# Reordering a two-layer audio tower's unit pipeline: AV split around the cross copy, u3 turned at the top of the step, half an FFN moved, and v's bias as a matmul

### What does this kernel compute?

```python
h = tok_ref(x, ...)                       # three patch convolutions, mean, + pos: 32 x 235 tokens of 128
h = h + ssm_ref(layernorm(h), ...)        # state space model over the 235 tokens
h = h + ffn_ref(layernorm(h), ...)        # one expert per sequence, y = gate * (x @ W_sel + b_sel)

# layer 1 attention, with x = layernorm(h)
q = relu(x @ Wq.T + bq); k = relu(x @ Wk.T + bk)
v = x @ Wv.T + bv;       a = sigmoid(x @ Wa.T + ba)
def step(carry, inp):
    s, z = carry
    s = a_t[:, :, None] * s + k_t[:, :, None] * v_t[:, None, :]
    z = a_t * z + k_t
    return (s, z), einsum('bi,bij->bj', q_t, s) / (sum(q_t * z) + EPS)
h = h + scan(step, ...)

# layer 1 FFN: each token to one of 16 experts, with a capacity; out = kept expert rows or x, by the route's probability
h = h + switch_ffn_ref(layernorm(h), switch_w, switch_b, expert_w, expert_b)
```

### What was edited?

Six things are moved or rewritten, all in `second` and what feeds it:

- AV: the four matmuls that need no cross block run first, and the two that do run after the cross copy.
- u3 of unit w is turned (transposed by PE and copied by ScalarE) at the top of the next step, behind AV, instead of at the end of its own; the cross block goes into `bk[6]`, the bank that it shares with the turned u3.
- The FFN of a unit's first sequence runs one step earlier, between levels 32 and 64; the weights are scaled a step earlier, at the end of GpSimd's body.
- ScalarE's order: u3 copy, h copies, half of plain, sigmoid of a, q, layer norm 4, k, the other half of plain, layer norm 3.
- The bias of v is written into PSUM by one matmul per half, as the sum of three bf16 parts made once by `bias_parts`, ahead of the v matmuls; ScalarE copies v out, where VectorE added the bias.
- VectorE computes the shift of layer norm 3 ahead of the routing steps `logit`, `merge` and `top`.

```diff
@@ -152,6 +152,8 @@
         wv = sb("wv", [P, P])
         wvx = sb("wvx", [P, VX])
         bvx = sb("bvx", [P, VX])
+        bvr = sb("bvr", [P, 2, VX])
+        bvp = sb("bvp", [P, TPB, VX], BF16)
         u3 = [sb(f"u3{i}", [P, BU, LP]) for i in range(2)]
         q = [sb(f"q{i}", [P, BU, LP]) for i in range(2)]
         k = [sb(f"k{i}", [P, BU, LP]) for i in range(2)]
...
@@ -420,8 +423,6 @@
                     pool.tensor_tensor(h2c[vp][:, :, :], v[vp][:, :, P + E + 1:VX],
                                        std3[vp][:, :].rearrange("p (m o) -> p m o", o=1).to_broadcast([P, NT, E]),
                                        ALU.mult).then_inc(s["h2c_ready"], 1)
-                if live(u + 1):
-                    scale_weights(u + 1)
                 if live(z):
 
                     need(pool, "ranks", z + 1)
...
@@ -453,10 +454,13 @@
                             out=slots, out_offset=bass.IndirectOffsetOnAxis(ap=slot[zp][:, m:m + 1], axis=0),
                             in_=pay[zp][:, m, :], in_offset=None, bounds_check=last_slot, oob_is_err=False)\
                             .then_inc(s[f"sent{zp}"], 16)
+                if live(u + 2):
+                    scale_weights(u + 2)
 
             pool.wait_ge(s["prefilled"], 16 * FILLS)
             last_slot = pool.to_reg(E * CAP - 1)
             scale_weights(0)
+            scale_weights(1)
             for u in range(U + 4):
                 body(u, u % 2)
 
...
@@ -654,24 +658,31 @@
                 if live(y):
                     need(pe, "near_placed", y * 4 + 4)
                     need(pe, "far_placed", y * 3 + 3)
-                    need(pe, "cross_placed", y + 1)
                     need(pe, "v_ready", y + 1)
                     F = P + E + 1
                     for b in range(BU):
                         pe.matmul(far_ps[:, b, 0:F], attn[:, b, 0, :], v[yp][:, b * TPB, 0:F], start=True, stop=True)
-                        pe.matmul(far_ps[:, b, F:2 * F], attn[:, b, 1, :], v[yp][:, b * TPB, 0:F],
+                        pe.matmul(far_ps[:, b, F:2 * F], attn[:, b, 2, :], v[yp][:, b * TPB + 1, 0:F],
                                   start=True, stop=False)
-                        mm = pe.matmul(far_ps[:, b, F:2 * F], attn[:, b, 2, :], v[yp][:, b * TPB + 1, 0:F],
+                    need(pe, "cross_placed", y + 1)
+                    for b in range(BU):
+                        mm = pe.matmul(far_ps[:, b, F:2 * F], attn[:, b, 1, :], v[yp][:, b * TPB, 0:F],
                                        start=False, stop=True)
                     mm.then_inc(s["av"], 1)
+                if live(w):
+                    need(pe, "u3_normed", w + 1)
+                    for m in range(NT):
+                        mm = pe.transpose(bk[6][:, m * P:(m + 1) * P], u3t[:, m, :], const("ident"))
+                    mm.then_inc(s["u3T"], 1)
+                level(1, 2)
+                if u == 0:
+                    expert_ffn(0, 0)
+                if live(u):
+                    expert_ffn(u, 1)
                 if live(w):
                     need(pe, "u3_ready", w + 1)
                     need(pe, "v_ready", w)
                     projection(2, 0, "a_mm")
-                level(1, 2)
-                if live(u):
-                    expert_ffn(u, 0)
-                    expert_ffn(u, 1)
                 level(2, 4)
                 if live(w):
                     projection(0, 1, "q_mm")
...
@@ -682,17 +693,23 @@
                 level(4, 16)
                 if live(w):
                     need(pe, "q_ready", w + 1)
+                    need(pe, "bias_parts", 1)
                     for half in (1, 0):
                         if half == 0:
                             need(pe, "k_ready", w + 1)
+                        pe.matmul(bk[half][:, 0:TPB * VX], ones_bf[:, :], bvp[:, :, :].rearrange("p t f -> p (t f)"),
+                                  start=True, stop=False, skip_group_check=True)
                         for t in range(TPB):
                             mm = pe.matmul(bk[half][:, t * VX:(t + 1) * VX],
-                                           u3[wp][:, half, t * TILE:(t + 1) * TILE], wvx[:, :], start=True, stop=True)
+                                           u3[wp][:, half, t * TILE:(t + 1) * TILE], wvx[:, :],
+                                           start=False, stop=(t == TPB - 1), skip_group_check=True)
                     mm.then_inc(s["v_mm"], 1)
                 if live(v_):
                     need(pe, "far_placed", v_ * 3)
                     need(pe, "h3", v_)
                 level(5, 32)
+                if live(u + 1):
+                    expert_ffn(u + 1, 0)
                 level(6, 64)
                 if live(y):
                     need(pe, "onehot_ready", y + 1)
...
@@ -721,16 +738,12 @@
                         near_level(1, b, kw, qs[wp]).then_inc(s["lv1"], 1)
                 if live(v_):
                     need(pe, "grown", v_ * LV + 7)
+                    if live(w):
+                        need(pe, "u3_ready", w + 1)
                     for b in range(BU):
-                        mm = pe.matmul(far_ps[:, 1, b * P:(b + 1) * P], kf[:, b * LP:b * LP + TILE],
+                        mm = pe.matmul(bk[6][:, b * P:(b + 1) * P], kf[:, b * LP:b * LP + TILE],
                                        qs[vp][:, b * LP + TILE:(b + 1) * LP], start=True, stop=True)
                     mm.then_inc(s["lv128"], 1)
-                if live(u):
-                    need(pe, "u3_normed", u + 1)
-                    need(pe, "u3_ready", u)
-                    for m in range(NT):
-                        mm = pe.transpose(bk[6][:, m * P:(m + 1) * P], u3t[:, m, :], const("ident"))
-                    mm.then_inc(s["u3T"], 1)
 
             stages(first, second)
 
...
@@ -841,19 +854,8 @@
                 wp, zp = 1 - par, par
                 if live(w):
                     act.preload_act_table_set(SIGMOID)
-                    need(act, "a_mm", w + 1)
-                    act.activation(a[wp][:, :, 0:L], two(bk[0][:, 0:W]), ACT.Sigmoid, bias=cols[:, 8:9])\
-                       .then_inc(s["a_ready"], 1)
-                    act.preload_act_table_set(LN_EXP)
-                if live(z):
-                    need(act, "prob_ready", z + 1)
-                    if live(z, 2):
-                        dma_slot(act, "plain_out", z, zp)
-                    for m in range(NT):
-                        pl = act.activation(plain[zp][:, m, :], pay[zp][:, m, 0:P], ACT.Identity,
-                                            scale=r0["gain"][:, m:m + 1], bias=r0["lift"][:, m:m + 1])
-                    pl.then_inc(s["plain_ready"], 1)
-                gate(1, u - GATE_2)
+                    need(act, "u3T", w + 1)
+                    act.copy(u3[wp][:, :, :].rearrange("p b t -> p (b t)"), bk[6]).then_inc(s["u3_ready"], 1)
                 if u == 0:
                     need(act, "pads_ready", PADS)
                 if live(u):
...
@@ -863,6 +865,19 @@
                     hp = bk[7].rearrange("p (b t f) -> p b t f", b=BU, t=TPB)
                     act.copy(ht[:, :, 0, :], hp[:, :, 0, :])
                     act.copy(ht[0:L - TILE, :, 1, :], hp[0:L - TILE, :, 1, :]).then_inc(s["h2_ready"], 1)
+                if live(z):
+                    need(act, "prob_ready", z + 1)
+                    if live(z, 2):
+                        dma_slot(act, "plain_out", z, zp)
+                    for m in range(NT // 2):
+                        act.activation(plain[zp][:, m, :], pay[zp][:, m, 0:P], ACT.Identity,
+                                            scale=r0["gain"][:, m:m + 1], bias=r0["lift"][:, m:m + 1])
+                if live(w):
+                    need(act, "a_mm", w + 1)
+                    act.activation(a[wp][:, :, 0:L], two(bk[0][:, 0:W]), ACT.Sigmoid, bias=cols[:, 8:9])\
+                       .then_inc(s["a_ready"], 1)
+                    act.preload_act_table_set(LN_EXP)
+                gate(1, u - GATE_2)
                 if live(w):
                     need(act, "q_mm", w + 1)
                     act.activation(q[wp][:, :, 0:L], two(bk[1][:, 0:W]), ACT.Relu, bias=cols[:, 6:7])\
...
@@ -873,6 +888,11 @@
                     need(act, "k_mm", w + 1)
                     act.activation(k[wp][:, :, 0:L], two(bk[0][:, 0:W]), ACT.Relu, bias=cols[:, 7:8])\
                        .then_inc(s["k_ready"], 1)
+                if live(z):
+                    for m in range(NT // 2, NT):
+                        pl = act.activation(plain[zp][:, m, :], pay[zp][:, m, 0:P], ACT.Identity,
+                                            scale=r0["gain"][:, m:m + 1], bias=r0["lift"][:, m:m + 1])
+                    pl.then_inc(s["plain_ready"], 1)
                 if live(u):
                     rstd_of(u, 3, ln[0])
                     need(act, "shift3", u + 1)
...
@@ -899,12 +919,13 @@
                                  [:, :, :, lo + n:lo + 2 * n]).then_inc(s["far_placed"], 1)
                 if live(v_):
```

(59 more changed lines are left out.)

### What did one profiled run look like?

One profiled execution on the slowest core, in us unless ns is written; L12 is line 12 of the kernel. 1 busy time (PEld: TensorE's weight loads), 2 busy tenths in 40 slices (PEclk: granted clock), 3 DMA queues, 4 the chain that ended last, 5 costly groups with the idle time before them and its releaser, 6 DMA issues.

```text
span 587.9 us, 14379 instructions
## 1 busy us (share of the span) xinstructions
PE 430.5 (73%) x5226; PEld 311.0 (53%) x5226; DVE 407.4 (69%) x1573; ACT 271.9 (46%) x617; POOL 247.2 (42%) x369
## 2 busy tenths in 40 slices
PE   1889999999997488878888888888874557545200
PEld 1666666656654156656666666666653437445100
DVE  6957676666765338999999999899988409535410
ACT  1222433324234277778788888788873323111000
POOL 4001011020040122345666566666444426777773
PEclk9989999999999679989999999999997679855555
DMA  5042121121210000011111111111000046111000
GB/s 176 18 161 89 45 89 47 51 84 46 66 42 1 9 11 11 13 44 45 45 39 40 39 37 38 31 39 31 26 25 25 22 128 221 44 39 34 11 20 1
DMA packets 26727, 29.15 MB, mean 50 GB/s; under 512 B 5287, under 2 KB 21269, under 8 KB 26400
## 3 DMA queue, kind: packets, MB, share of 16 engines
q1 hardware_dynamic: 21872, 23.37, 12.8%
q0 software_dynamic: 4352, 4.47, 2.9%
q10 hardware_dynamic: 432, 0.38, 0.2%
HBM read 15.06 MB, written 17.69 MB: 56 GB/s over the span
## 4 chain that ended last, share of the span: by engine, by line
PE 32%; DVE 27%; ACT 13%; POOL 13%; issue 12%; DMA 2%; DVEq 0%; POOLq 0%; SPq 0%
POOL out L467 11%; PE pair L509 4%; DVE k L1201 3%; PE pair L609 3%; PE pair L562 3%; PE pair L569 3%; ACT u3t L881 3%; DVE qs L1195 3%; DVE state L1140 3%; PE pair L581 2%; PE pair L651 2%; PE pair L661 2%; DVE ln_stats L1216 2%; PE pair L573 2%; DVE pay L1271 2%
## 5 line engine op out<-in xcount | busy, mean ns | idle before, releaser
L452 POOL DMA_INDIRECT slots<-pay,slot x64 | 67.2, 1050 | 22.3 <-issue 14.6
L395 POOL TENSOR_TENSOR qs<-xin 128x248 f32<-128x248 f32 x16 | 13.0, 814 | 136.2 <-DMA xin<-in_x 136.2
L467 POOL DMA_INDIRECT out<-res,u x56 | 54.9, 981 | 29.1 <-issue 16.8
L609 PEld LDWEIGHTS pair<-qs,k 128*32 128x32 f32 x2560 | 30.7, 114 | 52.6 <-DVE near L1212 40.3
L651 PE MATMUL pair<-u,wqka 128*128 128x470 f32 x96 | 51.1, 617 | 1.9 <-issue 1.0
L609 PE MATMUL pair<-qs,k 128*32 128x32 f32 x2560 | 40.1, 201 | 16.3 <-DVE near L1212 15.7
L407 POOL TENSOR_SCALAR h<-h,gbias 128x235 f32<-128x235 f32 x32 | 31.0, 970 | 34.9 <-DMA wsel<-in_we 34.9
L761 PE MATMUL pair<-wexp_c,ut 128*128 128x128 f32 x128 | 25.0, 357 | 26.9 <-DVE res L1388 26.9
L1388 DVE SCALAR_TENSOR_TENSOR res<-pair,u 128x128 f32<-128x128 f32 x56 | 15.8, 344 | 40.5 <-DMA out<-res,u 24.0
L1195 DVE TENSOR_TENSOR qs<-qs,prod 128x256 f32<-128x256 f32 x96 | 37.9, 395 | 7.5 <-PE pair L609 5.1
L420 POOL TENSOR_TENSOR h2c<-v,std 128x64 f32<-128x64 f32 x16 | 4.7, 292 | 88.3 <-DVE v L1367 77.3
(11 more groups left out here) (247 smaller groups left out, 1219.1 us busy)
## 6 DMA issues: line engine op xcount, KB each, us to landing
slots<-empty SPq DMA_DIRECT2D x12, 393.0 KB, 3.5
xin<-in_x SPq DMA_DIRECT2D x15, 248.0 KB, 2.8
u<-slots SPq DMA_DIRECT2D x14, 262.0 KB, 4.0
wsel<-in_we SPq DMA_DIRECT2D x32, 64.0 KB, 2.9
out<-plain SPq DMA_DIRECT2D x16, 128.0 KB
out<-plain SPq DMA_DIRECT2D x16, 107.0 KB
wexp<-in_wexp SPq DMA_DIRECT2D x1, 1024.0 KB, 4.8
bexp<-in_bexp SPq DMA_DIRECT2D x1, 1024.0 KB, 6.8
```

The costliest lines, as they stand in the source:

```text
L452: pool.indirect_dma_start(out=slots, out_offset=bass.IndirectOffsetOnAxis(ap=slot[zp][:, m:m + 1], axis=0), in_=pay[zp][:, m, :], in_offse ...
L467: pool.indirect_dma_start(out=out, out_offset=bass.IndirectOffsetOnAxis(ap=rows[e][:, m, P + 2:P + 3].bitcast(I32), axis=0), in_=res[e % R ...
L609: mm = pe.matmul(near_at(n, b)[32 * g:32 * g + 32, m * 32:m * 32 + 32], kk[:, at:at + 32], qq[:, at:at + 32], start=True, stop=True)
```

### How long did it take before?

| what | value |
|---|---|
| median of three runs | 589.31 us (587.77 to 589.78) |
| time of the profiled execution | 589.72 us |
| its span on the core | 587.9 us |
| PE busy | 430.5 us, 73% of the span |
| DVE busy | 407.4 us, 69% |
| ACT busy | 271.9 us, 46% |
| POOL busy | 247.2 us, 42% |
| mean granted clock of TensorE | 0.89 |

### Faster or slower?

The edit hardly moved the run time (-0.41%).

Over nineteen runs of each, the changed kernel took 585.18 us (583.45 to 587.02) against 588.14 us for the kernel before (585.80 to 590.26). The ratio is 0.9959, 95% interval 0.9946 to 0.9972: faster, by 0.0041 x 588.14 = 2.4 us, where 13 us had been forecast. The time lies just inside the upper end of the forecast range.

A forecast was written before the change was run, and what follows sets the result against it. VectorE, with 1.2 us per unit to spare, and ScalarE were taken to close the pipeline's loop. Of a possible 1.4 us per unit, two thirds, 0.9 us, on 14 of 16 units gave about 13 us: 576 us, range 567 to 586.

The forecast's parts named there:

- transfers and GpSimd taken as slack: Second half, after 460 us: scatters and expert stage keep their length; no term for GpSimd, plain stores or weight loads.
- The saving inside the engines: Sixteen-unit pipeline: v's bias addition 0.8 us plus VectorE's AV wait 0.6 us per unit; two thirds counted, 0.9 us.
- The rival on the other side: Pipeline: ScalarE binds, v copy and u3 behind a table load cost 0.4 us more per unit than saved; 595 us, slower 0.08.

### Why was the prediction partly right and mostly wrong?

The changed kernel took 585.18 us against 588.14, a gain of 2.4 us by the ratio; 576 us had been forecast, a gain of 13. The main cause of the shortfall is a new loop through SyncE, GpSimd and the scatter, which the prediction left out: it made the full steps of the pipeline 15.91 us long, where the kernel before took 15.07. With only SyncE's order altered, each unit's weight load ahead of a plain store instead of behind it (plain is a unit's output as it stands without its expert, stored to HBM), the kernel took 572.28 us and its full steps 14.54. With only plain's second half put back beside its first on ScalarE, it took 567.85 us and 14.27. Both orders mended at once was not run.

**The step that failed: transfers and GpSimd taken as slack.** The prediction added up VectorE, ScalarE and TensorE. Of the transfers it said only that the scatters keep their length; GpSimd, the plain stores and the weight loads had no term, so what they would cost was put at nothing without a reason. The change put half of plain behind k on ScalarE, so plain ended 10.5 us behind the cross copy (341.94 and 331.44 us), where it had ended 6.8 us behind it (344.90 and 338.11). SyncE issues the load of a unit's expert weights behind the store of plain, so the load left late: at 343.76 us, behind stores issued at 341.97, though TensorE had been done with its buffer since 334.8. The change also put the scaling of those weights at the end of GpSimd's step, one step ahead of their use. GpSimd waited 29.8 us for the weights between 280 and 460 us, 8.8 in the kernel before. The next unit's scatter stands behind the scaling, and VectorE, which may overwrite `pay` (a unit's rows) only when an older scatter has landed, waited up to 1.6 us in each of nine steps, 12.3 us in all; plain and the next load come after that. One round covers two steps: GpSimd began a scaling at 303.25 and, by way of the load that the chain leads to, at 335.23, so 32.0 us a round and 16.0 a step, which is the step that was measured (15.91 us against 15.07 before). Putting the scaling back at the top of GpSimd's step did not help (584.24 us): the late load and the scatter behind the scaling were still there.

The Trainium skill, page "DMA: Bandwidth & Descriptors", section "Anatomy of one DMA — SWDGE (gpsimd) path", says that DMA engines do not wait on semaphores and that any such wait happens on the issuing sequencer before dispatch. The trace agrees: the load, 9 us after its buffer came free, was issued only when SyncE had passed the wait for plain and the two stores.

**The saving inside the engines: near in size, wrong in its source.** The prediction gave 0.9 us per step to VectorE: two thirds of the 0.8 us of v's bias addition, which moved to ScalarE, and of the 0.6 us of its wait for AV. With the loop opened the full steps took 14.54 us (loads ahead of the stores) or 14.27 (plain in one piece) against 15.07, so 0.5 or 0.8 us less. ScalarE's wait for the projection of a fell from 9.8 to 0.2 us in the stretch, and its wait for the shift from 7.6 to 2.1. But the bias addition was not the source. With the loads first and the bias back on VectorE the kernel took 574.09 us, 1.8 us more than with v on ScalarE, which the intervals do not tell apart. The chain of waits from 300 to 420 us tells why: the addition, 798 ns in each step of the kernel before, is no piece of it there, and neither is the copy of v in the two runs with the loop opened. So its time gave next to nothing back when it moved. Nor was VectorE alone the engine to add up. Read in three pieces of 40 us, that chain was 31% VectorE in the kernel before, 34% ScalarE and 25% TensorE; with the loads first VectorE had a tenth of it, ScalarE 38% and TensorE 46%.

So even without the loop the forecast would have been near the time partly by luck. With the loads first, 9.2 us of the gain came from the fifteen steps (15 x (15.16 - 14.55)), for which 13 had been counted, and 8.3 us from an earlier first cross copy (222.45 against 230.72 us), for which nothing had.

**The rival on the other side did not come.** It had ScalarE bind, with the copy of v, and u3 behind a table load, holding the projection of a and the levels behind it, at 595 us. With the loads first both are in place, yet the full steps are 0.5 us shorter than before, and neither the copy of v nor that table load is a piece of the chain from 300 to 420 us. What the changed kernel lost came from another place.

**The start, which was not in the sum.** The first cross copy of the changed kernel came at 223.24 us instead of 230.72. These 7.5 us are more than the whole gain: the fifteen steps behind lost 3.9 us of them. In the kernel before, TensorE stood 6.0 us at the end of the first step, behind the normalization that it had to turn, with the state space model's last matmuls queued behind. Moving that turn alone into the next step did remove this stand, yet the first cross copy stayed at 230.67 us, the full steps rose to 16.34 and the kernel took 606.29 us. It was 3.3 us ahead at the second turn and lost this from 216 to 222 us, where TensorE's granted clock was 0.50, against 1.00 in the kernel before and in the changed one. The changed kernel had the higher clock sooner, 1.00 from 208 to 216 us against 0.69 before. Alone the turn does not pay; which of the other parts brings the start forward (the FFN half that fills the gap, ScalarE's order, AV in two parts) stays open; it was not tried part by part.

### What carries over to other kernels?

When a stage is moved within an engine's order, follow its output to the queue that carries it away and to everything that is issued behind it in that queue; a store that left some 4 us later in its step delayed an unrelated load here, and through it GpSimd, VectorE and ScalarE. GpSimd, busy 42% of the span before the change, still closed a loop: add up the round of waits, transfers included, over as many steps as there are buffers, and compare it with the step that the busy times suggest. Before counting an instruction's time as a saving, see whether it stands on the chain of waits: the 0.8 us of v's bias addition did not, and moving it gave next to nothing. And a part of a change taken alone can lose: the turn of u3 by itself cost 18.9 us.

### What did the runs show of the hardware?

GpSimd's scaling of the same 128x128 tile took a median of 602 ns in the kernel before and 1136 ns in the changed one. By the means from 280 to 460 us (606 and 1081 ns) the two scalings of a unit add 0.95 us to a round of two steps. The Trainium skill, page "GPSIMD Engine Reference", section "1. Specifications", says that GpSimd shares its SBUF interfaces with VectorE and contends with VectorE instructions in a two-port mode or with two SBUF inputs. The trace fits that in part: the scalings of 1.14 us ran beside VectorE's products qs and k, which have two SBUF inputs; but one in the kernel before that ran beside such a product, at 327.42 us, took 0.60 us, and there it was the product that took 0.65 us instead of 0.41. What decides which of the two pays was not tried.

From 243 us on, a pair of weight loads kept SyncE 3.9 to 4.7 us from the first issue to the end of the second in the changed kernel, and 3.9 to 5.1 in the kernel before; with the loads moved ahead of the stores it was 1.5 to 1.8 us. Single issues took up to 3.47 us in the changed kernel. Why an issue behind the stores takes that long was not tried; it was part of the round, but not what closed it, as with plain in one piece the pairs still took 3.9 to 4.8 us.

A table load of ScalarE took 1283 ns on average, and the next activation began some 0.01 us behind it (a load of 1.28 us at 330.36 us, the next start at 331.65, in the run with plain in one piece). The Trainium skill, page "ScalarE: Activation LUTs", section "What ACT_TABLE_LOAD costs", gives 1283 ns for the load as well, and 1380 ns of drain on top for every switch to a different set. No such drain stands in this trace, so here a switch is 1.28 us.
